# Attention masks: from identity products on TensorE to ScalarE writes into PSUM, with another place for the first projection unit

**Profiler page.** The page is one execution under the profiler, slowest core; times in us unless marked ns, Lnnn a source line. Parts: engine busy times, 40 slices in busy tenths (PEclk is TensorE's granted clock), DMA queues, the critical chain, the costliest instruction groups (busy, mean ns, idle before and its releaser), DMA issues.

```text
span 2884.4 us, 41710 instructions; the slowest of 8 cores (2875.0 to 2884.4 us)
## 1 busy us (share of the span) xinstructions
PE 2752.9 (95%) x14272; PEld 1317.6 (46%) x14272; DVE 1568.2 (54%) x2729; ACT 912.0 (32%) x1413; POOL 244.8 (8%) x363
## 2 busy tenths in 40 slices
PE   5999999999998899989999999999999999999995
PEld 3455555555544444434444444444444444444442
DVE  5434344444444467766666666666666752265544
ACT  3433344343333211233333333333333430052111
POOL 0100000000000000001111111111111100001222
PEclk9999999999999999999999999999999999999997
DMA  8531231131104254322222222222221465558996
GB/s 235 121 64 29 36 54 34 32 55 32 34 18 77 97 197 177 137 63 61 61 61 61 61 61 61 61 61 61 61 61 46 141 219 186 187 162 253 277 277 205
DMA packets 108651, 301.23 MB, mean 104 GB/s; under 512 B 44832, under 2 KB 45216, under 8 KB 102304
## 3 DMA queue, kind: packets, MB, share of 16 engines
q0 software_dynamic: 38512, 141.15, 20.3%
q1 hardware_dynamic: 69936, 157.42, 17.4%
HBM read 241.48 MB, written 90.70 MB: 115 GB/s over the span
## 4 chain that ended last, share of the span: by engine, by line
PE 86%; DMA 6%; DVE 3%; issue 2%; ACT 2%; SPq 0%; POOL 0%; DVEq 0%; ACTq 0%; POOLq 0%
PE ps L1603 35%; PE ps L1503 15%; PE ps L1668 14%; PE ps L1512 7%; PE ps L1582 6%; PE ps L1551 2%; PE ps L1562 2%; DMA ZZ<-zs 2%; DMA CF<-x 1%; DMA out<-YF 1%; PE ps L1536 1%; ACT PR L1292 1%; PE ps L1539 1%; PE ps L1537 1%; PE ps L1594 1%
## 5 line engine op out<-in xcount | busy, mean ns | idle before, releaser
L1603 PE MATMUL ps<-AT,WS 128*128 128x512 bf16 x2816 | 640.2, 381 | 6.4 <-DVE FX L951 6.1
L1668 PE MATMUL ps<-SL,ZZ 128*128 128x512 bf16 x2464 | 539.7, 382 | 17.1 <-DVE SL L1026 8.9
L1603 PE MATMUL ps<-HD,WS 128*128 128x512 bf16 x2112 | 484.8, 379 | 1.9 <-DVE XO L866 1.9
L1503 PE MATMUL ps<-AT,WQK 128*128 128x512 bf16 x2048 | 462.6, 379 | 0.0
L1603 PEld LDWEIGHTS ps<-AT,WS 128*128 128x128 bf16 x2816 | 275.8, 98 | 341.6 <-issue 11.4
L1668 PEld LDWEIGHTS ps<-SL,ZZ 128*128 128x128 bf16 x2464 | 241.8, 98 | 314.8 <-issue 29.1
L1603 PEld LDWEIGHTS ps<-HD,WS 128*128 128x128 bf16 x2112 | 206.3, 98 | 252.2 <-issue 3.2
L1503 PEld LDWEIGHTS ps<-AT,WQK 128*128 128x128 bf16 x2048 | 196.7, 98 | 217.0 <-issue 0.2
L817 DVE TENSOR_REDUCE STT<-ps 128x1 f32<-128x640 f32 (+4 forms) x256 | 177.9, 735 | 185.5 <-PE ps L1539 137.3
L837 DVE COPY PT<-ps 128x1024 bf16<-128x1024 bf16 (+2 forms) x176 | 96.4, 578 | 318.0 <-PE ps L1551 317.9
L1512 PE MATMUL ps<-WV,AT 128*128 128x512 bf16 x1024 | 234.2, 383 | 0.4 <-DMA WV<-wl 0.4
(11 more groups left out here) (147 smaller groups left out, 2730.1 us busy)
## 6 DMA issues: line engine op xcount, KB each, us to landing
ZZ<-zs SPq DMA_DIRECT2D x90, 704.0 KB, 5.9
zs<-ZS POOLq DMA_DIRECT2D x44, 640.0 KB, 5.6
WR<-wgu SPq DMA_DIRECT2D x44, 512.0 KB, 3.5
CF<-x SPq DMA_DIRECT2D x16, 1024.0 KB, 11.9
WQK<-wl POOLq DMA_DIRECT2D x32, 512.0 KB, 5.3
XO<-x SPq DMA_DIRECT2D x16, 1024.0 KB, 5.4
x1s<-XO POOLq DMA_DIRECT2D x16, 1024.0 KB, 4.7
zs<-ZB POOLq DMA_DIRECT2D x88, 128.0 KB, 2.6
```

The source lines that it names most:

```text
L1503: ins = e.matmul(o, w[:, k * P:(k + 1) * P], h1T(k, q * 512, 512), start=(k == 0), stop=(k == NKE - 1))
L1603: ins = e.matmul(bank(u, b), wset(n, w, k), moving(p, m, k), start=(k == 0 and m not in "547"), stop=(k == 7), skip_group_check=True)
L1668: return e.matmul(dbank(n, m), ZZ[ZSLOT[n, m]][:, k * P:(k + 1) * P], SL[k][:, s:s + 512], start=start, stop=stop, skip_group_check=True)
```

**Old kernel.**

| what | value |
|---|---|
| median of 3 runs | 2889.88 us (2888.03 to 2892.55) |
| the profiled execution: its own time; span of its slowest core | 2885.93 us; 2884.4 us |
| busy: TensorE, VectorE, ScalarE | 95%, 54%, 32% of the span |
| granted TensorE clock, mean of each core | 0.989 to 0.993 |
| 140 to 840 us: TensorE busy; ScalarE busy | 685.2 of 700 us; 272.2 us |
| 840 to 970 us: TensorE busy; ScalarE busy | 110.6 of 130 us; 52.2 us |
| granted clock in both stretches | 1.00 |
| one projection unit of 16 matmuls | 3.62 us |
| one `pv` product of 8 matmuls | 1.25 us |
| ScalarE: exponential of 128x640, and the read of its sum | 0.79 and 0.20 us |
| ScalarE: exponential of 128x256; cast of 128x512 out of PSUM | 0.46; 0.58 us |
| VectorE: maximum of 128x640 | 0.82 us |

**Computes.**

```python
# x: (8, 2048, 2048) f32; 16 heads of 128; window C = 512
qkv = einsum('bse,fe->bsf', layernorm(x), w_qkv)        # then split in q, k, v
# per chunk of 512 queries: keys of the chunk before and of this one (2C)
scores = einsum('bhnid,bhnjd->bhnij', qc, kc) * scale
band = (j >= i) & (j <= i + C)                          # i query, j key in 2C
scores = where(band & (kv_global >= 0), scores, finfo.min)
attn = einsum('bhnij,bhnjd->bhnid', softmax(scores), vc)
x = x + layernorm(attn @ w_out.T)
# then, with 8-bit weights (w - 128) * s of size 2048 x 5632:
x = x + layernorm(down(silu(gate(layernorm(x))) * up(layernorm(x))))
```

**Change tried.** For chunks 1 to 3 ScalarE copies the mask into the PSUM columns of the tile two ahead, right after the exponential that frees them and after waiting for that exponential's end; the score product of these columns then accumulates on it, and TensorE waits for the mask write instead of the exponential. The first two such tiles (i of 4 and 5) keep the product with the identity, and so does chunk 0. The function `masks` counts the writes. In `head_steps` the cuts become 1 and n - 1: of two units the first now stands ahead of the third tile's scores, the second behind the transposes, none in between.

```diff
@@ head_steps
-        cut = [n // 3, 2 * n // 3 if n > 1 else n]
+        cut = [1, max(1, n - 1)] if n > 1 else [0, n]
@@ semaphores
+        mk_w = sem("mk_w")
@@ scalar_program
+            e.wait_ge(c_mk, 32)
             for s in HEADS:
@@ ScalarE
+        def masks(i):
+
+            return max(0, i // 16 * 12 + max(0, i % 16 - 4) - 2)
+
         def act_exp(e, h, c, t):
...
             e.activation(probs(j, t), score_cols(c, t), AF.Exp,
                          bias=nb[i % 16], scale=1.0, accum_out=DEN[:, i:i + 1]
                          ).then_inc(ex_done, 1)
+            if 6 <= i + 2 < 4 * NCI and (i + 2) // 4 % 4 > 0:
+                e.wait_ge(ex_done, i + 1)
+                e.copy(ps0[:, (t % 2) * 1024 + 512:(t % 2) * 1024 + 768], MK[:]).then_inc(mk_w, 1)
@@ pe_scores
-            if i >= 2:
+            if c > 0 and i >= 6:
+                e.wait_ge(mk_w, masks(i + 1))
+            elif i >= 2:
                 e.wait_ge(ex_done, i - 1)
...
             e.matmul(ps0[:, lo + P:lo + 512], q, kk[:, k0 + P:k0 + 512], start=True, stop=True)
+            if i < 6:
+                e.matmul(ps0[:, lo + 512:lo + 768], IDB[:], MK[:], start=True, stop=False,
+                         skip_group_check=True)
             e.matmul(ps0[:, lo + 512:lo + 768].rearrange("p (a c) -> p a c", c=P), q, diag,
-                     start=True, stop=False)
-            e.matmul(ps0[:, lo + 512:lo + 768], IDB[:], MK[:], start=False, stop=True
-                     ).then_inc(sc_mm, 1)
+                     start=False, stop=True, skip_group_check=True).then_inc(sc_mm, 1)
```

**Estimate beforehand.** The prediction took TensorE to bound the 64 attention steps: 2889.9 us, less 13.5 for mask products and 18.5 for the moved unit, plus 1.5 for the last step, gave about 2859 us, range 2849 to 2874 us.

**Effect.** Faster: a run takes 1.2% less time than it did.

The changed kernel takes 2856.4 us, median of its runs, beside 2891.2 us for the kernel before in the same comparison; the ratio is 0.9876, 95% interval 0.9856 to 0.9895. That is about 35 us faster, where 31 were forecast (2859 us). Medians are over all executions of a kernel, while ratios leave out those in which the cores of a die ran at a lower clock, so that the kernel before has 2887.3 us as its median in the experiments, but 2883.4 us over the executions that its ratios rest on. The profiled execution took 2851.55 us; its slowest core has a span of 2850.0 us (2884.4 before), with a granted clock of 0.989 to 0.992 on all cores, as before.

What follows compares the result with a forecast made beforehand.

Steps and rivals of the forecast that it cites:

- What bounds the attention stretch: In the 64 attention steps TensorE sets the pace, busy 685 of 700 us against ScalarE's 272.
- The products: In the attention steps 190 of 192 mask products leave TensorE, about 0.105 us each; 13.5 of 20 us count.
- The moved unit: In two-unit steps the first projection unit fills the third and fourth tiles' wait for exponentials; 18.5 us in the sum.
- The last step: The last attention step, which has no projection units, gets about 1.5 us longer.
- No new wait elsewhere: Chain from a tile pair's scores to second mask, 3.9 us, is covered by 4.9 us of TensorE work; 1 us spare.
- The strongest way to the other side: Wait and write take 1.2 us a tile, not 0.5; most tile pairs wait on ScalarE; about 2905 us; slower: 0.07.

**Why the prediction was right, and where its sum was off.**

The prediction said 2859 us, from three terms: mask products gone from TensorE, a projection unit moved into a wait, and a longer last step. The kernel took 2856.4 us (2891.2 before in the same comparison, ratio 0.9876). All three mechanisms were there, and the main cause of the gain is the order: with the new order alone, and all masks still made by TensorE, the kernel took 0.9916 of the time before, and 63 of the 64 attention steps took 22.4 us less; the writes on top of it gave another 14.3 us of these steps, 36.7 in all.

- **What bounds the attention stretch.** The prediction took TensorE as the pace there, since it was busy 685 of 700 us and ScalarE 272. That holds: a three-unit step of chunk 2 got shorter by its four products (13.55 to 13.12 us), and ScalarE's 71.5 us of mask writes cost TensorE only two waits in the changed kernel, 2.1 us in its last step.
- **The products: 13.5 us forecast, 14.3 measured on top of the order.** It priced a product at the distance between starts (0.105 us), not at its record (0.272 us), and held that the products of the first two tiles in chunks 1 and 3 lie in front of a wait of `pv` for VectorE's copy. Both are shown. With the products of these first two tiles put back, 60 of them in the 63 steps, these got 1.0 us longer; with the 62 of the third and fourth tiles put back, 6.5 us. The wait of `pv` itself shows it too: 15 waits and 8.1 us on core 5 before, 41 waits and 15.0 us after.
- **The moved unit: 18.5 us forecast, 22.4 measured. This is the term of the sum that was mis-sized.** The prediction read the idle time of two-unit steps from the group's row (16.9 us), put it at "rather 20" by distances of starts, and then took 18.5 in its sum without a reason. The 20 was the better figure. A matmul's record reaches past its place in the row of starts, so the idle time between records is too short by that tail at every wait: the second wait of a two-unit step is 0.23 us by the records and 0.40 by starts (0.78 us from tile to tile, where 0.38 is usual), about 0.16 us more. The row has 32 waits; two of them, 0.9 us, lie in the last step, where no unit fills them. The other 30 are 16.2 us by the records and about 21 by starts; the order alone took 20.8 out of these steps. By starts, the order alone made two-unit steps shorter by 1.75 us in chunk 2 (12.37 to 10.62) and by 1.3 and 1.1 us in chunks 1 and 3, on average. The first step, whose wait lies in chunk 0 and ahead of 140 us, where the row begins, and was left out of the sum (0.9 us by the records), gave 1.3 us more.
- **The last step: 1.5 us longer forecast, about 1.** Its third and fourth tiles now wait for the writes: 2.73 and 1.28 us from start to start instead of 2.28 and 0.78. It gets back 0.4 us by its lost products, so that on core 5 it is 0.6 us longer. On the other cores it is up to 2.3 us longer still, for two reasons that the prediction didn't have. On cores 1, 2 and 6 the first product of the output projection waits 2.2 to 3.4 us for its rows by DMA (in the kernel before 1.2 to 2.3 us on three cores); why they come later wasn't looked into. On cores 3, 4 and 7 the granted clock fell to 0.50 within the step, behind its two waits: it averages 0.63 from 926 to 940 us there, where in the kernel before it is 1.00 on seven cores and 0.88 on one in the like stretch.
- **No new wait elsewhere, with 1 us to spare.** The prediction set a chain of 3.9 us, from a tile pair's scores to the second mask, against 4.9 us of other work on TensorE. In a two-unit step of chunk 1 the chain took 3.60 us (859.38 to 862.98) and TensorE asked for the second mask 4.81 us after the same start (864.19), so 1.2 us were to spare. The estimate of 1.49 us a tile was high, 1.29 was measured.
- **The strongest way to the other side** was that exponential and write take longer than the work that covers them. It didn't come about, but how near it lies is shown by the writes with the old order: there no unit covers the chain in two-unit steps, TensorE waited 34.9 us for the writes, and the kernel took 2896.2 us, 1.0044 of the time before, although the same 190 products are gone. The two halves of the change aren't a sum: in the 63 steps the writes are worth 14.3 us with the new order and cost 10.2 us with the old one. Some 8 of these 10.2 us are a price that the prediction nowhere counted: behind the longer waits the granted clock fell to 0.50 in some steps, and a unit took 5.30 us instead of 3.62.

What this doesn't settle: why the clock fell behind the waits of some steps and not of others with the same waits, and what its fall in and behind the last step, seen on six of eight cores in the changed kernel and on one before, costs the kernel as a whole; nothing was run on either.

**What to carry to other kernels.**

Work moved from the bounding engine to an idle one lengthens the chain by which buffers come free; look for the steps where nothing covers that chain before counting the time as gained, and reorder first. Price a removed matmul by the distance between starts, and then ask for each place what the next wait is: where the work behind it waits for another engine anyway, the removal only lengthens that wait. Size a wait of TensorE by starts too, since the idle column leaves out the tail of the record before it. And count a longer wait twice: for itself, and for the clock that it can cost the work behind it.

**What the runs showed of the hardware.**

- Short waits can cost TensorE its clock. With the writes and the old order, TensorE worked 0.65 us of 3 us, and its granted clock then went from 1.00 to 0.50, that is from 2.4 to 1.2 GHz, for about 3 us; the unit that followed took 5.30 us instead of 3.62. This befell 5 of the 15 two-unit steps of chunks 1 to 3 on core 5 and some steps on every other core; in the kernel before, whose two waits in such a step are together 0.96 us shorter, it befell none of the 63 steps on any core. The Trainium skill, "TensorE: Matmul & The Clock Gate", section "What's actually happening", says that the slow level is the default and that activity releases it; the trace agrees as to the two levels (0.50 and 1.00 of full clock) and to idleness ahead of the fall.
- ScalarE writes a mask of 128x256 from SBUF into PSUM in 0.376 us; with the wait for the exponential's end it puts off the next exponential by 0.5 us (1.29 us from start to start instead of 0.78).
- The changed kernel has 190 score products add to a mask that ScalarE left in PSUM. The Trainium skill, "PSUM — Partial Sum Buffer", section "The four PSUM rules", says that writes of ScalarE neither set nor clear the bits by which a matmul decides between adding and overwriting, and that any matmul that wrote an element has left its bit set. In this kernel the first tile in each of the two buffers still has its mask by a product (tiles i of 4 and 5). No run here took that product away, so the trace shows no more than that its two records are there.
